# Row sums and condition term of the first two groups by ScalarE instead of TensorE; first queries in chunks

**Profile.** One profiled execution on the slowest core, in us unless ns is written; L12 is line 12 of the kernel. 1 busy time (PEld: TensorE's weight loads), 2 busy tenths in 40 slices (PEclk: granted clock), 3 DMA queues, 4 the chain that ended last, 5 costly groups with the idle time before them and its releaser, 6 DMA issues.

```text
span 409.3 us, 11325 instructions
## 1 busy us (share of the span) xinstructions
PE 393.5 (96%) x4778; PEld 334.4 (82%) x4778; DVE 304.8 (74%) x419; ACT 220.2 (54%) x418; POOL 261.4 (64%) x213
## 2 busy tenths in 40 slices
PE   6999999999999999999999999999999999999963
PEld 5899998898888878887887887888888887889952
DVE  2478425216406899879988999798899889985896
ACT  5338375244455577538654945694468538435341
POOL 5243009520406676977697699578767977695995
PEclk9899999999999999999999999999999999999995
DMA  7880086535167005581556276337814640160142
GB/s 238 279 268 18 5 290 211 168 120 183 44 155 174 14 2 169 135 239 42 158 161 183 74 192 188 91 83 192 236 34 124 191 141 26 45 188 3 53 154 105
DMA packets 38705, 55.01 MB, mean 134 GB/s; under 512 B 9712, under 2 KB 23280, under 8 KB 38008
## 3 DMA queue, kind: packets, MB, share of 16 engines
q1 hardware_dynamic: 38656, 54.31, 44.9%
HBM read 41.96 MB, written 11.02 MB: 129 GB/s over the span
## 4 chain that ended last, share of the span: by engine, by line
PE 80%; POOL 7%; issue 5%; DVE 4%; DMA 1%; ACT 1%; SPq 1%; DVEq 0%; POOLq 0%
PE psum L456 24%; PE psum L458 23%; PE psum L457 23%; PE psum L615 6%; PE psum L635 3%; POOL s L1363 1%; POOL w L1372 1%; POOL s L1355 1%; DMA stage<-in_WvO_dram 1%; PE psum L518 1%; POOL x_res L1329 1%; DVE comb_c L1013 1%; POOL x_more L1329 1%; POOL x_lo L1302 0%; DVE wv_lo L976 0%
## 5 line engine op out<-in xcount | busy, mean ns | idle before, releaser
L456 PE MATMUL psum<-sf_hi,wq_hi 128*128 128x512 f32 (+1 forms) x288 | 108.6, 377 | 0.6 <-POOL sf_lo L1334 0.6
L458 PE MATMUL psum<-sf_hi,wq_lo 128*128 128x512 f32 (+1 forms) x288 | 105.5, 366 | 0.0
L457 PE MATMUL psum<-sf_lo,wq_hi 128*128 128x512 f32 (+1 forms) x288 | 105.3, 366 | 0.0
L829 ACT ACTIVATE qT<-psum,bq_c 128x512 f32<-128x512 f32 (+1 forms) x72 | 46.1, 640 | 73.8 <-PE psum L458 73.5
L456 PEld LDWEIGHTS psum<-sf_hi,wq_hi 128*128 128x128 f32 x288 | 54.2, 188 | 13.9 <-issue 4.6
L458 PEld LDWEIGHTS psum<-sf_hi,wq_lo 128*128 128x128 f32 x288 | 54.3, 188 | 9.1
L457 PEld LDWEIGHTS psum<-sf_lo,wq_hi 128*128 128x128 f32 x288 | 54.3, 189 | 8.4 <-issue 0.2
L1355 POOL TENSOR_TENSOR s<-s,comb 128x640 f32<-128x640 f32 x30 | 47.6, 1586 | 19.9 <-DVE s L1069 19.3
L1372 POOL TENSOR_TENSOR w<-s,t_red 128x640 f32<-128x640 f32 x30 | 38.2, 1276 | 33.0 <-DVE t_red L1085 33.0
L1302 POOL TENSOR_TENSOR x_lo<-x_raw,x_hi 128x864 fp32r<-128x864 f32 x16 | 32.9, 2056 | 28.5 <-ACT x_hi L761 28.5
L1069 DVE STREAM_TRANSPOSE s<-psum 128x1024 f32<-128x1024 f32 x30 | 36.5, 1221 | 16.6 <-PE psum L615 16.6
(11 more groups left out here) (130 smaller groups left out, 807.6 us busy)
## 6 DMA issues: line engine op xcount, KB each, us to landing
x_raw<-in_xrT_dram SPq DMA_DIRECT2D x16, 432.0 KB, 5.2
x_tok<-in_xrow_dram SPq DMA_DIRECT2D x6, 864.0 KB
x_res<-in_xT_dram SPq DMA_DIRECT2D x16, 256.0 KB, 6.4
out_dram<-x_res SPq DMA_DIRECT2D x16, 256.0 KB, 2.5
x_more<-in_xT_dram SPq DMA_DIRECT2D x14, 256.0 KB, 4.7
out_dram<-x_more SPq DMA_DIRECT2D x14, 256.0 KB, 8.1
adj_a<-in_adj_dram SPq DMA_DIRECT2D x8, 440.0 KB, 4.3
adj_b<-in_adj_dram SPq DMA_DIRECT2D x8, 440.0 KB, 4.5
```

The source lines that it names most:

```text
L456: nc.tensor.matmul(ps, a_hi(c), b_hi(c), start=(c == 0), stop=False)
L457: nc.tensor.matmul(ps, a_hi(c), b_lo(c), start=False, stop=False)
L458: mm = nc.tensor.matmul(ps, a_lo(c), b_hi(c), start=False, stop=(close and c == FC - 1))
L829: nc.scalar.activation(qT[:, hp, toks], main_bank(("query", g, o))[:, 0:toks.stop - toks.start], ACT.Identity, bias=bq_c[:, hp:hp + 1]).th ...
```

**Starting point.**

- median of 3 runs: 408.76 us (407.24 to 409.2)
- profiled execution: 411.08 us, span 409.3 us, mean granted clock 0.985
- PE busy: 393.5 us (96%)
- DVE / ACT / POOL busy: 304.8 / 220.2 / 261.4 us
- PE idle from 60 to 130 us: none
- longest PE wait of the whole span: 6.8 us in three pieces, at the last heads (line 663)
- PE wait at the last group's first query (line 456, on GpSimd's sf_lo): 0.6 us

**Reference program.**

```python
row_zero = v.sum(-1) == 0
q_exp = jnp.where(row_zero[..., None], 0.0, q[:, None, :])      # condition vector, off for rows that sum to 0
self_feat = jnp.concatenate([v, q_exp], -1) @ W_self.T + b_self  # (32, 128, 512)
output = self_feat
for d in range(2):                                               # two directions of the adjacency
    qh = (self_feat @ Wq[d].T + bq[d]).reshape(B, N, H, dh)      # 16 heads of 32
    kh = (self_feat[:, :20] @ Wk[d].T + bk[d]).reshape(B, 20, H, dh)
    aff = einsum('bnhd,bmhd->bnhm', qh, kh) / sqrt(dh)           # masked by A.sum(-1) > 0, plus a label bias
    w = softmax(aff)
    output = output + (w @ self_feat[:, :20]) through Wout[d] + bout[d]
return v + relu(output)
```

**Change tried.** Groups 0 and 1 get their row sums, mask and plane in the way of groups 2 to 7. Their tokens are loaded into a place of their own during the key products; ScalarE sums them between the last eight key evictions; the store of the sums and the first spread stand in SyncE's order ahead of the second adjacency load; the plane of group 0 is made between value evictions 4 to 7, that of group 1 between the first queries. The one-hot and ones matmuls and GpSimd's folds are gone. Self features of groups 0 and 1 are now summed by VectorE, then rounded by ScalarE, and half of the remainders move to GpSimd. In the first and the last group the first two queries run their first three chunks before either runs its fourth. The plane reads the row sums with a stride, in the order in which they were stored (before, in another order).

```diff
+        with ExitStack() as first:
+            gap = sb("gap", [P, FC, 2 * F], F32, first)
+            first_tok = sb("first_tok", [P, 2, GB, F], F32, first)
...
-        MAIN = [("sum", 0, 0)] + [("self", 0, o) for o in range(FC)] + [("sum", 1, 0)] + [("query", 0, o) for o in range(HP)]
+        MAIN = [("self", 0, o) for o in range(FC)] + [("query", 0, o) for o in range(HP)]
...
             def load_tokens(g):
-                if g == 2:
+                if g < 2:
+                    sp.wait_ge(kv_mm, NKV)
+                elif g == 2:
                     sp.wait_ge(w_split, LOADS - FC)
                 else:
-                    sp.wait_ge(rows_summed, (g - 2) * GB)
-                sp.dma_start(x_tok[0:R].rearrange("p b f -> p (b f)"), xrow[g]).then_inc(tok_full, 16)
+                    sp.wait_ge(rows_summed, g * GB)
+                sp.dma_start(tokens(g)[0:R].rearrange("p b f -> p (b f)"), xrow[g]).then_inc(tok_full[g % 2], 16)
 
             def store_sums(g):
-                sp.wait_ge(rows_summed, (g - 1) * GB)
-                sp.dma_start(sum_dram, row_sum[0:R, :]).then_inc(rows_stored, 16)
+                sp.wait_ge(rows_summed, (g + 1) * GB)
+                sp.dma_start(sum_dram[g % 2], row_sum[0:R, g % 2, :]).then_inc(rows_stored, 16)
 
             def spread_sums(g):
-                sp.wait_ge(rows_stored, (g - 1) * 16)
-                if g == 2:
-                    sp.wait_ge(sums_done, 2)
-                else:
-                    sp.wait_ge(planed, (g - 2) * FC * GB)
-                sp.dma_start(x_sum[:], sum_dram.rearrange("r b -> (r b)").partition_broadcast(P)
+                sp.wait_ge(rows_stored, (g + 1) * 16)
+                if g > 0:
+                    sp.wait_ge(planed, g * FC * GB)
+                sp.dma_start(x_sum[:], sum_dram[g % 2].rearrange("r b -> (r b)").partition_broadcast(P)
                              ).then_inc(rows_full, 16)
...
+            load_tokens(0)
+            load_tokens(1)
             spread_comb(0, 0)
             for i in range(WO + FC, LOADS):
                 load_weight(i)
+            store_sums(0)
+            spread_sums(0)
+            store_sums(1)
             load_adj(0, 1)
...
             for i in range(3, NVAL):
                 write_values(i)
+                if i == 7:
+                    spread_sums(1)
...
-            def sums(g):
-                ps = fresh(("sum", g, 0))
-                pe.wait_ge(x_summed, (g + 1) * 2)
-                nc.tensor.matmul(ps[:, 0:REST], ones[:], x_sum[:], start=True, stop=True).then_inc(sums_done, 1)
-
             def self_features(g, o):
                 ps = fresh(("self", g, o))[:, 0:REST]
                 cols = slice(o * P, (o + 1) * P)
                 if o == 0:
                     pe.wait_ge(x_split, (g + 1) * 2)
                 mm = three_pass(ps, lambda c: wv_hi[:, o, c, :], lambda c: wv_lo[:, o, c, :],
-                                lambda c: x_hi[:, c, :], lambda c: x_lo[:, c, :], close=(g >= 2))
-                if g < 2:
-                    if o == 0:
-                        pe.wait_ge(onehot_done, g + 1)
-                    mm = nc.tensor.matmul(ps, cvec[:, cols], onehot[:, 0:REST], start=False, stop=True)
+                                lambda c: x_hi[:, c, :], lambda c: x_lo[:, c, :])
                 mm.then_inc(sf_mm, 1)
 
+            def query_chunk(g, o, c):
+                hp, toks = query_span(g, o)
+                ps = main_bank(("query", g, o))[:, 0:toks.stop - toks.start]
+                cols = slice(hp * P, (hp + 1) * P)
+                hi, lo = (t[:, c].rearrange("p b n -> p (b n)")[:, toks] for t in (sf_hi, sf_lo))
+                if g == 0 and o % FC == 0:
+                    pe.wait_ge(w_split, split_index(WQ + o // FC * FC) + c + 1)
+                if o == 0 and c < 2:
+                    pe.wait_ge(sf_split, g * 2 + c + 1)
+                elif o == 0:
+                    pe.wait_ge(sf_lowered, g * 2 + c - 1)
+                nc.tensor.matmul(ps, wq_hi[:, c, cols], hi, start=(c == 0), stop=False)
+                nc.tensor.matmul(ps, wq_hi[:, c, cols], lo, start=False, stop=False)
+                mm = nc.tensor.matmul(ps, wq_lo[:, c, cols], hi, start=False, stop=(c == FC - 1))
+                if c == FC - 1:
+                    mm.then_inc(q_mm, 1)
+
             def queries(g, o):
-                hp, toks = query_span(g, o)
-                ps = fresh(("query", g, o))[:, 0:toks.stop - toks.start]
-                cols = slice(hp * P, (hp + 1) * P)
-
-                def feature_ready(c):
-                    if g == 0 and o % FC == 0:
-                        pe.wait_ge(w_split, split_index(WQ + o // FC * FC) + c + 1)
-                    if o == 0 and g < 2:
-                        pe.wait_ge(sf_split, g * FC + c + 1)
-                    elif o == 0 and c < 2:
-                        pe.wait_ge(sf_split, 2 * FC + (g - 2) * 2 + c + 1)
-                    elif o == 0:
-                        pe.wait_ge(sf_lowered, (g - 2) * 2 + c - 1)
-
-                if o == 0 and g < 2:
-                    pe.wait_ge(kv_lowered, g + 1)
-                three_pass(ps, lambda c: wq_hi[:, c, cols], lambda c: wq_lo[:, c, cols],
-                           lambda c: sf_hi[:, c].rearrange("p b n -> p (b n)")[:, toks],
-                           lambda c: sf_lo[:, c].rearrange("p b n -> p (b n)")[:, toks],
-                           feature_ready).then_inc(q_mm, 1)
+                fresh(("query", g, o))
+                for c in range(FC):
+                    query_chunk(g, o, c)
+
+            def opening_queries(g):
+                for o in range(2):
+                    fresh(("query", g, o))
+                    for c in range(FC - 1):
+                        query_chunk(g, o, c)
+                for o in range(2):
+                    query_chunk(g, o, FC - 1)
...
             def spread_plane(g, b):
-                act.wait_ge(masked, g - 1)
+                act.wait_ge(masked, g + 1)
                 act.wait_ge(cvec_turned, 4)
-                if g == 2:
-                    act.wait_ge(sf_mm, 2 * FC)
+                if g == 0:
+                    act.wait_ge(kv_mm, NKV)
                 else:
-                    act.wait_ge(sf_summed, (g - 2) * FC)
+                    act.wait_ge(sf_summed, g * FC)
                 for o in range(FC):
-                    nc.scalar.activation(plane[:, o, b, :], x_sum[:, b * R:(b + 1) * R], ACT.Identity,
+                    nc.scalar.activation(plane[:, o, b, :], x_sum[:].rearrange("p (r b) -> p b r", b=GB)[:, b], ACT.Identity,
                                          bias=bself_c[:, o:o + 1], scale=cvec_b[:, o, g * GB + b:g * GB + b + 1]
                                          ).then_inc(planed, 1)
 
             def round_kept(g, o):
-                act.wait_ge(sf_summed, (g - 2) * FC + o + 1)
-                act.wait_ge(kv_filled, g + 3)
+                act.wait_ge(sf_summed, g * FC + o + 1)
+                act.wait_ge(kv_filled, g + 1)
                 nc.scalar.activation(sf_hi[:, o], sf[g % 2][:, o], ACT.Copy).then_inc(sf_rounded, 1)
...
                 key_out(i)
                 if i % 2 == 0:
                     round_weight(WO + i // 2)
+                if i >= 8:
+                    sum_rows(i // 4 - 2, i % 4)
             round_x(0, 0)
             round_x(0, 1)
             for i in range(NVAL):
                 value_out(i)
                 if i < 8:
                     round_weight(WQ + i)
+                if 4 <= i < 8:
+                    spread_plane(0, i - 4)
             fill_kv(0)
             for o in range(FC):
-                self_out(0, o)
+                round_kept(0, o)
+            round_x(1, 0)
             query_out(0, 0)
-            query_out(0, 1)
-            round_x(1, 0)
-            query_out(0, 2)
-            query_out(0, 3)
             round_x(1, 1)
-            for o in range(4, HP):
+            for o in range(1, HP):
                 query_out(0, o)
-                sum_rows(2, o - 4)
+                if o < 5:
+                    spread_plane(1, o - 1)
+                if o >= 4:
+                    sum_rows(2, o - 4)
             for g in range(G - 1):
                 n = g + 1
-                if n < 2:
-                    round_self(n, 0)
-                    fill_kv(n)
-                    keep_self(n, 0)
-                    self_out(n, 1)
-                    self_out(n, 2)
-                    round_self(n, 3)
-                    exponent(g, 0)
-                    keep_self(n, 3)
-                else:
-                    fill_kv(n)
-                    for o in range(FC):
-                        round_kept(n, o)
-                    exponent(g, 0)
+                fill_kv(n)
+                for o in range(FC):
+                    round_kept(n, o)
+                exponent(g, 0)
                 exponent(g, 1)
...
             def sum_self(g, o):
                 dve.wait_ge(sf_mm, g * FC + o + 1)
```

(142 more changed lines are left out.)

**Outcome.** The edit saved 0.63% of the run time.

The changed kernel takes 406.62 us (median of 20 runs, 405.16 to 408.6) against 409.47 us (20 runs, 407.24 to 411.75) for the kernel before: ratio 0.9937, 95% interval 0.992 to 0.9954, so 0.63% or about 2.6 us faster (the interval is 1.9 to 3.3 us; the two medians differ by 2.85 us). The time lies inside the predicted range (404.3 to 411.8), but 1.8 us under the 408.4 us that were given as likeliest, and the gain that I had cancelled out to about zero is there.

A forecast was written before the change was run, and what follows sets the result against it. TensorE bounds the kernel where the change acts; 4.0 us of possible gain (3.4 removed work, 0.6 chunks) is cancelled to about zero by losses up to the first query, giving 408.4 us, range 404.3 to 411.8.

The forecast's parts named there:

- loss at the first query: Group 0's first query: delayed adjacency load, value writes and evictions lose all 1.9 + 0.8 us saved and 1.3 us more.
- Removed work: TensorE, 60 to 130 us: two ones products of about 0.9 us and eight one-hot matmuls at 0.2 us save 3.4 us.
- The chunked first queries: Last group's first query: running chunks first should remove the 0.6 us wait for sf_lo.
- Planes among the evictions: ScalarE, after value eviction 5: three planes of 1.57 us among the evictions; eviction 9 moves from 89.5 to about 95 us.
- The groups behind: Groups behind lose nothing: VectorE's extra work in group 0's softmax is about 2 us, against some 4 us to spare.

**Why the prediction was right in its mechanism and wrong in the size of the loss.**

**The main cause of the outcome.** The change takes work from TensorE, which had no idle time in this stretch, and that work is worth its full length. The prediction said this too, but set against it a loss at the first query that cancelled it: 408.4 us was given as likeliest, which is nearly the time before. With the two ones products and the eight one-hot matmuls left out, and beside them only the making of the one-hot matrices, the kernel was 2.9 us faster (ratio 0.993), and its trace shows 3.04 us less between the seventh key eviction (a landmark in the opening, ahead of everything that was changed) and group 1's first scores: two products of 0.72 us and eight matmuls of 0.196 us are 3.01 us. The whole change, which adds ScalarE and VectorE work and moves transfers, gives 2.6 us (ratio 0.9937).

**Removed work: right, slightly over.** The prediction put it at 3.4 us with 0.9 us for a ones product. (It writes 1.8 us for the two in one place and 1.9 in another.) That was the length of a row of two overlapping records. The second ones product starts at 96.26 us and the next product's second matmul at 97.21 us; with 0.23 us off for that product's first, 0.72 us are left. The measured sum is 3.04 us.

**The chunked first queries: right place, size under.** Forecast 0.6 us in the last group, where the first query waited for GpSimd's remainder. Put alone on the kernel before, the chunks shorten the section from the last group's scores to the end by 0.86 us and do nothing in the first group. In the changed kernel, where the first group's remainders come late, they save another 0.45 us up to the first scores: with the chunks taken out of it the kernel took 407.72 us.

**The loss at the first query: the step that failed.** The prediction had 4.0 us lost there (the 2.7 us saved, and 1.3 us more). Measured against the kernel that only lacks the condition matmuls it is 1.29 us. The chain named was the right one. ScalarE's new row sums delay a store, and the store delays the adjacency load in SyncE's order. From the adjacency data VectorE and GpSimd make the label bias that SyncE spreads (the comb spread), and behind that stand the writes of the values to DRAM. These free the buffers for the value evictions (ScalarE copies value 0 to 9 out of PSUM), which stand ahead of the fill of group 0's features and of the first query. Moving that one store behind the adjacency loads brought the load 2.2 us and the fill 0.9 us earlier, and gave back 0.87 us of the 1.29. What makes the other 0.42 us isn't shown. The links, counted from the seventh key eviction, before and after, in us:

```
                              before    after   difference  forecast
adjacency load issued          15.84    24.17      +8.3        +8
it is there (VectorE starts)   23.09    28.47      +5.4        +5
comb spread issued             30.78    33.00      +2.2      (not asked)
value eviction 5               38.02    40.09      +2.1        +4.5
fill (behind eviction 9)       47.50    49.82      +2.3        about +5.5
```

Up to the second line the forecast holds. The error is in the third: from the adjacency data to the comb spread it took 7.7 us before, and I let it take as long after. It takes 4.5 us now. Behind it the distances are again nearly those of before (7.2 and 7.1 us to eviction 5). VectorE's timeline of the kernel before shows why, and of the changed kernel what became of it:

```profile
66.65 2.15 DVE L1005 TENSOR_TENSOR adj_b<-adj_b,wb_r 128x880 f32<-128x880 int32 x1
...
70.06 2.32 DVE L1016 TENSOR_SCALAR comb_c<-comb_c,bb_r 128x80 f32<-128x80 f32 x1
```

```profile
69.56 1.07 DVE L981 TENSOR_TENSOR adj_b<-adj_b,wb_r 128x880 f32<-128x880 int32 x1
...
71.89 0.26 DVE L992 TENSOR_SCALAR comb_c<-comb_c,bb_r 128x80 f32<-128x80 f32 x1
```

Beside them, GpSimd in the kernel before, and in the changed kernel:

```profile
65.82 2.05 POOL L1302 TENSOR_TENSOR x_lo<-x_raw,x_hi 128x864 fp32r<-128x864 f32 x1
67.84 1.95 POOL L1317 TENSOR_TENSOR x_pair<-x_raw 128x432 f32<-128x432 f32 x1
...
70.47 1.85 POOL L1421 MEMSET v_bd<- 128x1024 f32 x2
```

```profile
64.67 4.08 POOL L1252 TENSOR_TENSOR x_lo<-x_raw,x_hi 128x864 fp32r<-128x864 f32 x2 [18.56 <-ACT x_hi L761]
68.67 1.86 POOL L1350 MEMSET v_bd<- 128x1024 f32 x2
72.23 0.73 POOL L1257 TENSOR_TENSOR comb_c<-comb_c,count 128x80 f32<-128x80 f32 x1 [1.70 <-DVE comb_c L992]
```

Before, VectorE's multiply of the adjacency fell on GpSimd's second subtraction, and its addition of the bias on a fold and a memset: 2.15 and 2.32 us where 1.07 and 0.26 us do. With the folds gone GpSimd's two subtractions follow each other directly and are over at 68.7 us, ahead of the multiply. The last link, GpSimd's product of comb and count, also stands behind the folds and the memset in its order; in the kernel before it starts at 72.46 us, right behind the memset and the bias addition.

That the data arrive later is not what shortens the section from their arrival to the comb spread. In the second trace of the kernel before, VectorE starts on the data 2.86 us behind GpSimd's first subtraction, and the section takes 8.4 us:

```profile
60.20 2.06 POOL L1302 TENSOR_TENSOR x_lo<-x_raw,x_hi 128x864 fp32r<-128x864 f32 x1 [13.38 <-ACT x_hi L761]
...
63.06 1.07 DVE L1000 TENSOR_REDUCE count<-adj_b 128x80 f32<-128x880 int32 x1 [3.75 <-DMA adj_b<-in_adj_dram]
...
71.45 2.42 SPq L308 DMA_DIRECT2D comb<-comb_c  x4
```

With the store moved behind the adjacency loads in the changed kernel, VectorE starts at nearly the same distance, 2.81 us, and the comb spread is issued at 72.05 us, 4.8 us later:

```profile
64.45 4.08 POOL L1252 TENSOR_TENSOR x_lo<-x_raw,x_hi 128x864 fp32r<-128x864 f32 x2 [18.38 <-ACT x_hi L761]
...
67.26 1.07 DVE L976 TENSOR_REDUCE count<-adj_b 128x80 f32<-128x880 int32 x1 [4.92 <-DMA adj_b<-in_adj_dram]
```

The four traces with the folds have 7.7 to 8.5 us for the section, the three without 4.5 to 4.8 us. The folds were in the diff as removed work of an engine off the limit, and I gave them no credit; that they are gone shortens the very chain that I was adding up by about 3 us. This is read from the traces; no run takes out the folds alone.

The Trainium skill, in "SBUF — State Buffer", section "SBUF: two separate sides", says that a VectorE operation with two inputs in SBUF and a GpSimd operation that reads SBUF exclude each other from a shared port pair. The multiply agrees with that: in the kernel before it takes 2.15 us and ends 0.9 us behind GpSimd's subtraction, and in the changed kernel it takes 1.07 us, though a memset, which only writes, runs on GpSimd beside it.

**Planes among the evictions.** The prediction charged 1.57 us for each four planes. They take 1.98 us, and with the planes reading without a stride a single one takes 466 ns in place of 582. Still, value evictions 5 to 9 span 9.2 us after and 9.0 us in the first trace before: most of the planes fell into time in which ScalarE had waited for the value writes to land.

**The groups behind.** Forecast: nothing lost there. From group 0's first scores to group 1's it is 0.54 us less, the length of the three one-hot matmuls there (0.59 us) nearly whole, with four sums and two wider subtractions more on VectorE. That held.

**Sum.** 3.04 us of removed work and 0.87 us from the chunks in the last group, less 1.29 us at the first query, is 2.6 us, the measured gain. The prediction had 3.4 and 0.6 less 4.0, about zero; its 408.4 us lies another 0.4 us under the 408.76 us it started from, for which it gives no term. The likeliest time was off by the loss, which was put three times too high. That the measured time still lies in the range says little, as the range is 7.5 us wide and the change moved the time by 2.6 us; a faster kernel had a chance of 0.36, no more than one within half a per cent.

**What to carry to other kernels.**

Work removed from an engine that never idles in a stretch can be added up from the distance of starts, and it comes off the end; the question is only what new wait the replacement brings. When that wait is the end of a long chain through other engines, go through the diff for what it removes from those engines too: an operation "off the critical path" may be lengthening the chain's own links, and an operation that takes twice its usual length is the mark of it. And look at the order of the issuing queue: one store that waits for a late producer holds back all transfers behind it, and here moving it by two places gave back 0.87 of the 1.29 us lost.

**What the runs showed of the hardware that I had not expected.**

A small ScalarE activation (128 x 108, fp32) takes 466 ns when its input is contiguous and 582 ns when it reads every fourth element, 16 bytes apart. The Trainium skill, in "SBUF — State Buffer", section "Door 1: The DMA port swizzle", describes lines of 16 bytes in SBUF with a penalty for each access that goes on to a new line, and calls a stride of up to 4 fp32 elements free. The penalty agrees with this case; the free stride doesn't: at exactly 4 elements each access is on a new line, and the activation takes 25% longer.

Two executions of the unchanged kernel differ in two places and hardly elsewhere. One is the opening: the seventh key eviction starts at 42.46 us in the first and at 40.70 us in the second. The first shows TensorE waiting 1.6 us for the remainder of a weight, working for about a microsecond, and then running at a granted clock of 0.50, the lower of its two levels (1.2 GHz), from 11.5 to 14.5 us. The matmuls are 0.267 us apart there and 0.147 us around it. In the changed kernel's trace, which has the same code in this stretch, there is neither, and that is most of the 2.5 us between the two at the seventh key eviction (39.99 us). The windows from 10 to 15 us, before and after (us, then busy time with the number of instructions of each engine, granted clock, DMA share, GB/s; 0.66 is the mean of the two levels over the 5 us):

```profile
10.00:15.00 5.00, 4.72 (x21) 4.72 (x22) 2.34 (x4) 1.25 (x3) 0.95 (x1) 0.66 1.08 375
```

```profile
10.00:15.00 5.00, 5.00 (x34) 4.72 (x33) 3.40 (x5) 1.50 (x4) 1.72 (x2) 1.00 1.09 366
```

The other place is the middle. From the first to the 25th transposition of scores the two traces differ by 1.86 us (231.05 and 232.91), for a cause that I did not find; the list of TensorE's waits has 1.4 and 2.1 us of "issue" before the score matmuls in them. Comparing sections between events of the same kind took both out, and resolved 0.4 us, where the 95% interval of the runs is 1.4 us wide.
